# Pairwise interactions of 32 embeddings: TensorE's sums in batches of two rounds in place of three

## The chip, the core and the metric

The kernel runs on one core of a Trainium2 chip. Its time is the device time of one execution in microseconds; the median of three runs is given, and beside it the time of the one execution that the hardware profiler recorded.

## What is computed

For each of 1024 samples, 32 embedding rows of 64 numbers are gathered from 32 tables. For each of the 496 pairs of embeddings a 64x64 matrix of its own gives one number. These, the sum of each embedding and 16 dense features go through three dense layers, all in fp32.

```
e = stack([tbl_f[ids[:, f]] for f in 0..31], axis=1)          # (1024, 32, 64)
z = sum(e, axis=-1)
outer = einsum('bpd,pde,bpe->bp', e[:, II], kernels, e[:, JJ])  # 496 pairs
h = concat([z, outer, dense_ctx], axis=1)
h = relu(h @ W_top1 + b_top1)
h = relu(h @ W_top2 + b_top2)
y = h @ W_top3
```

## The kernel before

**Blocks, pairs and units.** The samples are worked in four blocks of 256 (W). Embeddings are handled two at a time: a pair is two neighbouring embeddings of one block, 16 pairs a block, 64 in all. POOL gathers a pair with four indirect DMAs (L353, 256 in all). TensorE (PE) transposes it (L499), VectorE (DVE) copies the transpose to x2 (L444), and ScalarE (ACT) sums each embedding (L385). Pairs come from the highest number down.

The interactions are cut into 64 units a block, 256 in all. A unit multiplies embeddings with their 64x64 matrices on PE (L530, L532, or L518 for a natural unit) and leaves 128x1024 numbers in one of three slots of t_ps. DVE multiplies a slot with the partner embeddings, and by that frees it. Two units are a round. What remains is a sum over 64 numbers. It is taken in one of two ways:

- In 24 of the 32 rounds of a block DVE writes the product to one of eight slots of prod (L469, L473), and PE sums it with a matrix of ones into z_ps (L549, function sum_round). One round is four matmuls side by side in the columns of the array, each issued as two passes.
- In the other eight, the natural rounds (NAT_ROUNDS), the samples lie on the partitions, DVE writes to one of two slots of prod_nat (L457), and ACT sums it with 16 activations per unit (L416, "reduce" in the list below). The results are transposed into z_ps at the end of a generation ("nat sums", L560).

A block has two generations of 16 rounds. At the end of each, ACT evicts z_ps (L422). Once a block the embedding sums are transposed on PE (L568) and copied twice by ACT (L401, L402).

**The list.** The order of all this is computed beforehand (lines 206 to 249) as a list of pairs, units, sums, reductions and so on, and PE, ACT and DVE each walk through this one list in order and wait on semaphores. A pair is put in when an assumed clock says that its gather has landed. PE's sums are put in batch by batch: BATCHES holds the rounds that PE sums (not the natural ones), A_BATCH at a time within a generation, and a batch goes into the list as soon as SUM_LAG = 3 units stand behind its last round:

```
if batches < len(BATCHES) and units - SUM_LAG >= A_ROUND * (BATCHES[batches][-1] + 1):
    sum_batch()

    if summed < due:
        plan.append(("embedding sums", summed))
```

So the embedding sums of a block can only stand directly behind a batch. At the end, layer 1 of the first half stands ahead of the batches that are left.

**Waits that matter here.** PE's unit s waits until DVE has multiplied unit s - 3 (T_SLOTS) and until the pairs that it needs are copied. DVE's product waits for a free slot of prod (sum_round) or of prod_nat (ACT's reduction two natural units earlier). A pair's transpose waits for its gather, for the copy of the pair before and, behind embedding sums, for ACT's two copies of them, as all share xt_ps. The embedding sums wait for ACT's sums of all 16 pairs of the block. POOL gathers eight pairs ahead.

Of the kernel before, what the change touches and what calls it, by code (L numbers as in the profile page):

```python
# [103 lines left out]
def build(nc, ids, tables, kmat, dense_t, w1, b1, w2, b2, w3, out):  # L104
# [12 lines left out]
    SUM_LAG = 3  # L117
    K_AHEAD = 2
    NAT_LAG = 2
    A_BATCH = 3  # L120

    with ExitStack() as ctx:
        def sb(name, shape, dt=fp32):
# [64 lines left out]
        for gen in range(ALL_GENS):  # L188
            here = [g for g in T_ROUNDS if g // ROUNDS_A_Z == gen]
            BATCHES += [here[k:k + A_BATCH] for k in range(0, len(here), A_BATCH)]  # L190
        T_SUPERS = [s for s in range(BLOCKS * S) if s // A_ROUND % ROUNDS not in NAT_ROUNDS]
# [514 lines left out]
```

How the kernel before makes its waits and increments, by code:

```python
        @block.sync  # L301
        def _(sp):
            def pair_gathered(n):
                sp.wait_ge(s_gather[n % X_SLOTS], GATHERED * (n // X_SLOTS + 1))
            sp.wait_ge(s_ids[0], 16)
            for c in range(K_CHUNKS):
                if c >= K_AHEAD:
                    pair_gathered(c - K_AHEAD)
                sp.dma_start(k_sb[:, c * K_HALF:c * K_HALF + K_HALF], kmat[c]).then_inc(s_k[c], 16)
            sp.wait_ge(s_const, 6)
            for row in (DENSE_ROW, D + DENSE_ROW):
                sp.dma_start(z_sb[row:row + DENSE, LAST_Z, :], dense_t).then_inc(s_dense, 16)
            sp.dma_start(b1_sb[:, :], b1).then_inc(s_small, 16)
            sp.dma_start(b2_sb[:, :], b2).then_inc(s_small, 16)
            sp.dma_start(w3_sb[:, :], w3).then_inc(s_small, 16)
            for zt in range(LAST_Z):
                pair_gathered(NF + 4 + 2 * zt)
                sp.dma_start(w1_sb[:, zt, :], w1[:, zt]).then_inc(s_w, 16)
            pair_gathered(NF + 4 + 2 * LAST_Z)
            sp.dma_start(w1_sb[0:D, LAST_Z, :], w1[0:D, LAST_Z]).then_inc(s_w, 16)
            sp.dma_start(w1_sb[D:PART, LAST_Z, :], w1[0:D, LAST_Z]).then_inc(s_w, 16)
            sp.dma_start(w2_sb[:, :, :].rearrange("p (t k) n -> p t (k n)", t=2), w2).then_inc(s_w, 16)
            sp.wait_ge(s_hact, evicted(len(LAYERS) - 1)[0])
            sp.wait_ge(s_hdve, evicted(len(LAYERS) - 1)[1])
            sp.dma_start(out, y_sb[:, :]).then_inc(s_out, 16)
            sp.wait_ge(s_out, 16)
```

## Time and profile before

| | |
|---|---|
| median of 3 runs | 470.15 us (468.7 to 470.79) |
| the profiled execution | 471.75 us |
| its span, first to last instruction | 469.7 us |
| mean granted TensorE clock | 0.993 |
| busy: PE / DVE / ACT / POOL | 428.6 / 326.2 / 332.7 / 242.7 us |

Read a profile of this kernel by stages. Up to some 43 us the embeddings arrive; from there to 414 us PE alternates between units and sums; the three layers follow. A busy time of PE includes the modelled tails of its matmuls, so the distance from one start to the next tells more. The views used below are the page (busy times, chain of work that ended last), the timeline of single engines, in which equal neighbours are merged (x24 is 24 instructions, three rounds), and a table of stretches.

### The profile page before, as it was taken

What the parts mean: (1) busy time and instruction counts of PE and PEld (TensorE: products, weight loads), DVE (VectorE), ACT (ScalarE), POOL (GpSimd) and SP (SyncE); (2) the same over time, 40 slices, a digit from 0 to 9 for tenths busy, and PEclk for the clock granted to TensorE, in tenths of its full rate; (3) what the DMA queues carried; (4) which work ended last, traced back from release to release, by engine and by line L of the source; (5) the groups of instructions that cost most, each with busy time, mean ns of one, the idle gap of its engine ahead of it and who ended that gap; (6) DMA issues with size and microseconds to landing.
All of it is one profiled execution on the core that took longest, in us unless ns stands there. A gap on an engine that the chain in (4) does not pass through costs nothing.

```text
span 469.7 us, 9786 instructions
## 1 busy us (share of the span) xinstructions
PE 428.6 (91%) x2880; PEld 232.6 (50%) x2880; DVE 326.2 (69%) x333; ACT 332.7 (71%) x2600; POOL 242.7 (52%) x261
## 2 busy tenths in 40 slices
PE   0277999979999998989999999999999999999997
PEld 0144455545655545445654455555645555544432
DVE  2156888867878886878788788888887779730011
ACT  2228798899658997999389989994889699701101
POOL 6777777777777777777777777773000000000000
PEclk9999999998999999989999999999999999999999
DMA  4444444112223211111111111111000000000000
GB/s 161 118 117 147 131 124 123 27 26 50 50 58 87 49 29 28 29 26 27 29 27 27 29 26 30 28 28 17 1 2 1 1 2 1 1 2 0 0 0 0
DMA packets 12214, 19.52 MB, mean 42 GB/s; under 512 B 5089, under 2 KB 5217, under 8 KB 12162
## 3 DMA queue, kind: packets, MB, share of 16 engines
q0 software_dynamic: 8192, 8.40, 9.7%
q1 hardware_dynamic: 3682, 10.36, 6.9%
q8 instruction: 23, 0.38, 0.3%
q10 hardware_dynamic: 288, 0.13, 0.2%
q14 instruction: 29, 0.24, 0.2%
HBM read 18.88 MB, written 0.00 MB: 40 GB/s over the span
## 4 chain that ended last, share of the span: by engine, by line
PE 70%; ACT 10%; issue 7%; DVE 7%; POOL 5%; DMA 1%; DVEq 0%; ACTq 0%; POOLq 0%
PE t_ps L530 26%; PE z_ps L549 17%; PE t_ps L518 10%; ACT prod_nat L416 8%; POOL x_nat L353 5%; PE t_ps L602 4%; DVE prod L473 4%; PE t_ps L615 3%; PE xt_ps L499 3%; PE t_ps L532 2%; PE z_ps L560 2%; DVE prod_nat L457 2%; ACT x_junk L385 2%; PE xt_ps L602 2%; DVE x L444 1%
## 5 line engine op out<-in xcount | busy, mean ns | idle before, releaser
L353 POOL DMA_INDIRECT x_nat<-in_tbl,ids_all x256 | 242.2, 946 | 78.9 <-issue 75.3
L416 ACT ACTIVATE prod_nat<-prod_nat 128x64 f32<-128x64 f32 x1024 | 244.7, 240 | 15.0 <-DVE prod_nat L457 14.7
L473 DVE TENSOR_TENSOR prod<-t_ps,x 128x1024 f32<-128x1024 f32 x176 | 206.2, 1214 | 19.6 <-PE t_ps L532 17.3
L530 PE MATMUL t_ps<-x,k_sb 64*128 64x256 f32 x768 | 197.9, 396 | 12.1 <-DVE prod_nat L457 4.5
L416 ACT ACTIVATION_READ_ACCUMULATOR prod_nat<-prod_nat 128x1 f32 x1024 | 191.0, 187 | 0.0
L532 PE MATMUL t_ps<-x,k_sb 64*128 64x256 f32 x704 | 183.3, 397 | 0.0
L530 PEld LDWEIGHTS t_ps<-x,k_sb 64*128 64x128 f32 x768 | 138.3, 190 | 62.4 <-issue 47.6
L532 PEld LDWEIGHTS t_ps<-x,k_sb 64*128 64x128 f32 x704 | 125.9, 190 | 0.0
L457 DVE TENSOR_TENSOR prod_nat<-t_ps,x_nat 128x1024 f32<-128x1024 f32 x64 | 77.0, 1216 | 21.9 <-PE t_ps L518 14.0
L549 PE MATMUL z_ps<-prod,select 128*32 128x512 f32 x768 | 89.0, 596 | 0.0
L385 ACT ACTIVATE x_junk<-x_nat 128x64 f32<-128x64 f32 x256 | 61.4, 241 | 24.2 <-DMA x_nat<-in_tbl,ids_all 24.1
L518 PE MATMUL t_ps<-k_sb,x 64*128 64x512 f32 x256 | 69.1, 630 | 1.7 <-issue 1.1
L444 DVE COPY x<-xt_ps 128x256 f32<-128x256 f32 x64 | 26.7, 418 | 44.1 <-PE xt_ps L499 44.0
L499 PE MATMUL xt_ps<-ident,x_nat 128*128 128x128 f32 x128 | 28.9, 309 | 23.1 <-DMA x_nat<-in_tbl,ids_all 19.9
L549 PEld LDWEIGHTS z_ps<-prod,select 128*32 128x32 f32 x768 | 21.7, 109 | 55.7 <-issue 36.2
L385 ACT ACTIVATION_READ_ACCUMULATOR x_junk<-x_nat 128x1 f32 x256 | 47.8, 187 | 0.0
L499 PEld LDWEIGHTS xt_ps<-ident,x_nat 128*128 128x128 f32 x128 | 13.6, 146 | 54.5 <-issue 41.0
L518 PEld LDWEIGHTS t_ps<-k_sb,x 64*128 64x128 f32 x256 | 22.9, 190 | 22.3 <-issue 21.6
L484 DVE TENSOR_SCALAR k_sb<-t_ps,b_sb 128x512 f32<-128x512 f32 x5 | 3.7, 750 | 38.1 <-PE t_ps L602 20.9
L422 ACT COPY z_sb<-z_ps 128x512 f32<-128x512 f32 x8 | 4.7, 586 | 31.3 <-PE z_ps L560 31.3
L469 DVE TENSOR_TENSOR prod<-t_ps,x 128x1024 f32<-128x1024 f32 x16 | 19.5, 1218 | 7.2 <-PE t_ps L532 7.2
L371 ACT ACTIVATE k_sb<-t_ps,b_sb 128x512 f32<-128x512 f32 x4 | 2.8, 688 | 25.0 <-PE t_ps L602 14.8
(41 smaller groups left out, 142.5 us busy)
## 6 DMA issues: line engine op xcount, KB each, us to landing
k_sb<-in_kmat SPq DMA_DIRECT2D x16, 512.0 KB, 3.4
x_nat<-in_tbl,ids_all POOLq DMA_INDIRECT x256, 2.5
w_sb<-in_w SPq DMA_DIRECT2D x4, 256.0 KB
w_sb<-in_w SPq DMA_DIRECT2D x1, 512.0 KB
w_sb<-in_w SPq DMA_DIRECT2D x2, 128.0 KB
z_sb<-in_dense_t SPq DMA_DIRECT2D x2, 64.0 KB
ids_all<-in_ids ACTq DMA_DIRECT2D x1, 96.0 KB, 4.0
ids_all<-in_ids ACTq DMA_DIRECT2D x1, 32.0 KB, 1.6
```

Source lines behind the costliest of these rows:

```text
L353: nc.gpsimd.indirect_dma_start(x_nat[:, b % X_BLOCKS, c, D * f:D * f + D], None, tables[f], bass.IndirectOffsetOnAxis(ap=ids_all[:, at:at ...
L385: last = nc.scalar.activation(x_junk[:, n % 2, c, f % 2, :], x_nat[:, b % X_BLOCKS, c, D * f:D * f + D], COPY, accum_out=x_sums[:, b % 2, ...
L416: last = nc.scalar.activation(part, part, COPY, accum_out=z_nat[:, gen % 2, c, k % SUB, row:row + 1])
L444: nc.vector.tensor_copy(x2_of(b)[:, m, :], xt_ps[:, 0:W]).then_inc(s_x2, 1)
L457: nc.vector.tensor_tensor(view(prod_nat[:, q % NAT_SLOTS, :]), view(t_ps[:, s % T_SLOTS, :]), xj, ALU.mult).then_inc(s_prod, 1)
L473: last = nc.vector.tensor_tensor(dst[:, :, at:at + n, :], src[:, :, at:at + n, :], xj, ALU.mult)
L499: last = nc.tensor.transpose(xt_ps[:, c * PART:c * PART + PART], x_nat[:, b % X_BLOCKS, c, 2 * D * m:2 * D * m + 2 * D], ident[:, :])
L518: last = nc.tensor.matmul(t_ps[:, s % T_SLOTS, HB * r:HB * r + HB], x2_of(b)[rows, a, samples], k_sb[rows, k * PART:k * PART + HB], start= ...
L530: nc.tensor.matmul(t_ps[:, s % T_SLOTS, j * W:j * W + W], k_sb[0:D, at], x2_of(b)[0:D, a, :], start=True, stop=True)
L532: last = nc.tensor.matmul(t_ps[:, s % T_SLOTS, HB + j * W:HB + j * W + W], k_sb[D:PART, at], second, start=True, stop=True)
L549: last = nc.tensor.matmul(z_ps[ROWS * c:ROWS * c + ROWS, :], selector(k), prod[:, q % P_SLOTS, c % 2 * HB:c % 2 * HB + HB], start=opens, s ...
L602: last = nc.tensor.matmul(bank(q + r), w1_sb[:, zt, (n + r) * PART:(n + r) * PART + PART], z_sb[:, zt, cols(h)], start=False, stop=(gen == ...
```

## The change

A_BATCH goes from 3 to 2. BATCHES then has 48 entries in place of 32, and the list is computed anew from it, so that sums, pairs, reductions and embedding sums stand at other places between the units. No operation is added or left out.

```diff
     SUM_LAG = 3
     K_AHEAD = 2
     NAT_LAG = 2
-    A_BATCH = 3
+    A_BATCH = 2
```

Between two batches stand now mostly eight units (6 to 11, and three ahead of layer 1), then six or four. Some places of the list, with units and rounds numbered through all blocks:

| | before | after |
|---|---|---|
| first batch | behind unit 10: rounds 0, 1, 3 | behind unit 6: rounds 0, 1 (ahead of pair 6) |
| embedding sums of block 0 | behind unit 42 and rounds 17 to 19 | behind unit 40 and rounds 17, 18 |
| pair 32 | behind the nat sums of generation 2 | ahead of them |
| embedding sums of block 2 | behind unit 154 and rounds 72, 74, 75 | behind unit 152 and rounds 72, 74 |
| last batch | rounds 125 to 127, behind layer 1 | rounds 126, 127, behind layer 1 |

## Rows read from the trace of the kernel before

**Rows 1.** Page, section 1: busy us (share of the span) x instructions

```profile
PE 428.6 (91%) x2880; PEld 232.6 (50%) x2880; DVE 326.2 (69%) x333; ACT 332.7 (71%) x2600; POOL 242.7 (52%) x261
```

**Rows 2.** Page, section 4: the chain that ended last, by engine

```profile
PE 70%; ACT 10%; issue 7%; DVE 7%; POOL 5%; DMA 1%; DVEq 0%; ACTq 0%; POOLq 0%
```

**Rows 3.** Timeline, PE, 397 to 408 us: start us, us, operation; L549 is the sums

```profile
397.00 2.78 PE L549 MATMUL z_ps<-prod,select 128*32 128x512 f32 x24
...
400.67 0.38 PE L530 MATMUL t_ps<-x,k_sb 64*128 64x256 f32 x1
...
401.53 0.38 PE L530 MATMUL t_ps<-x,k_sb 64*128 64x256 f32 x1
...
403.39 0.45 PE L530 MATMUL t_ps<-x,k_sb 64*128 64x256 f32 x1
...
404.52 0.45 PE L530 MATMUL t_ps<-x,k_sb 64*128 64x256 f32 x1
...
407.84 0.64 PE L549 MATMUL z_ps<-prod,select 128*32 128x512 f32 x4
```

**Rows 4.** Timeline, DVE, same stretch; [idle before <- releaser]

```profile
400.88 1.23 DVE L457 TENSOR_TENSOR prod_nat<-t_ps,x_nat 128x1024 f32<-128x1024 f32 x1 [1.70 <-PE t_ps L518]
```

**Rows 5.** Timeline, PE, 220 to 230 us; L499 transposes a pair

```profile
220.25 2.78 PE L549 MATMUL z_ps<-prod,select 128*32 128x512 f32 x24
...
222.96 0.44 PE L499 MATMUL xt_ps<-ident,x_nat 128*128 128x128 f32 x2
...
223.33 0.48 PE L530 MATMUL t_ps<-x,k_sb 64*128 64x256 f32 x1
...
224.29 0.38 PE L530 MATMUL t_ps<-x,k_sb 64*128 64x256 f32 x1
...
228.07 0.44 PE L499 MATMUL xt_ps<-ident,x_nat 128*128 128x128 f32 x2
...
229.51 0.64 PE L549 MATMUL z_ps<-prod,select 128*32 128x512 f32 x4
```

**Rows 6.** Timeline, DVE, around 104, 202 and 300 us

```profile
104.12 1.23 DVE L457 TENSOR_TENSOR prod_nat<-t_ps,x_nat 128x1024 f32<-128x1024 f32 x1 [2.23 <-ACT prod_nat L416]
...
202.26 1.23 DVE L457 TENSOR_TENSOR prod_nat<-t_ps,x_nat 128x1024 f32<-128x1024 f32 x1 [1.49 <-ACT prod_nat L416]
...
300.37 1.22 DVE L457 TENSOR_TENSOR prod_nat<-t_ps,x_nat 128x1024 f32<-128x1024 f32 x1 [1.06 <-ACT prod_nat L416]
```

**Rows 7.** Timeline, ACT, around 94, 182 and 202 us

```profile
94.55 0.36 ACT L401 COPY z_sb<-xt_ps 32x256 f32<-32x256 f32 x1 [1.65 <-PE xt_ps L568]
...
181.63 0.59 ACT L422 COPY z_sb<-z_ps 128x512 f32<-128x512 f32 x1 [2.68 <-PE z_ps L560]
...
182.94 0.26 ACT L416 ACTIVATE prod_nat<-prod_nat 128x64 f32<-128x64 f32 x1
...
202.07 0.24 ACT L385 ACTIVATE x_junk<-x_nat 128x64 f32<-128x64 f32 x1
...
203.02 0.24 ACT L416 ACTIVATE prod_nat<-prod_nat 128x64 f32<-128x64 f32 x1
```

**Rows 8.** Timeline, PE, 205 to 207 us

```profile
205.09 0.58 PE L530 MATMUL t_ps<-x,k_sb 64*128 64x256 f32 x1 [0.32 <-DVE prod L473]
...
206.76 1.98 PE L518 MATMUL t_ps<-k_sb,x 64*128 64x512 f32 x4
```

**Rows 9.** Windows: PE, PEld, DVE, ACT, POOL busy (x), PEclk, DMA share, GB/s

```profile
91.34:110.05 18.71, 15.53 (x102) 8.63 (x100) 13.65 (x14) 17.03 (x140) 14.20 (x15) 0.91 0.17 29
191.89:208.67 16.78, 14.90 (x99) 8.22 (x97) 13.61 (x14) 16.78 (x142) 12.81 (x14) 0.90 0.16 29
```

**Rows 10.** Timeline, PE, the transposes of pairs 3, 6 and 15

```profile
23.98 0.69 PE L499 MATMUL xt_ps<-ident,x_nat 128*128 128x128 f32 x2 [1.51 <-DMA x_nat<-in_tbl,ids_all]
...
38.98 0.44 PE L499 MATMUL xt_ps<-ident,x_nat 128*128 128x128 f32 x2 [0.61 <-DMA x_nat<-in_tbl,ids_all]
...
86.53 0.44 PE L499 MATMUL xt_ps<-ident,x_nat 128*128 128x128 f32 x2
```

## The prediction

> **What bounds the kernel now.** I began with the page. TensorE (PE) is busy for 91% of the span and no other engine for more than 71% [rows 1]; the chain of work that ended last runs through PE for 70%, through ScalarE (ACT) for 10% and through VectorE (DVE) for 7% [rows 2]. So PE is the bound, but a busy PE is a modelled one: where it waits less than a matmul's tail, the page shows no idle time. What it waits for has to be read from the distances between starts, and that is the second view, PE's timeline.
>
> I call the time from the start of one batch of sums to the start of the next an interval; there are 31 of them. Take one late in the run, with no pair of embeddings in it: 397.00 to 407.84, 10.84 us for three rounds and eight units. A unit that waits for nothing is 0.87 us after the one before (400.67 to 401.53), and one that waits for DVE to free a slot of t_ps is 1.13 after it (403.39 to 404.52) [rows 3]. The wait begins at the fifth unit behind the sums: three slots are full by then and DVE's pace rules. On the other side DVE has drained its three slots while PE summed, and stands idle for 1.70 us until the first unit behind the batch is there [rows 4]. So here neither engine is full: PE outruns DVE within the burst, and starves it within the batch. That is what smaller batches can smooth.
>
> An interval in the middle of the run looks otherwise. From 220.25 to 229.51, 9.26 us, lie three rounds (2.71, the distance to the next row), two pairs (0.37 each, 222.96 to 223.33) and six units; 2.71 + 0.74 + 6 x 0.87 = 8.67, and 0.59 is left [rows 5]. Of that, 0.4 is the price of changing from one kind of matmul to another: the unit behind a transpose takes 0.96 (223.33 to 224.29), and a pair, a unit and the way to the sums take 1.44 (228.07 to 229.51), 0.2 more than 0.37 + 0.87 [rows 5]. So only 0.2 us is waiting, and PE is nearly full there.
>
> Then there are three places where ACT holds the others up. DVE waits 2.23, 1.49 and 1.06 us at 104, 202 and 300 us for ACT to have reduced a natural product, as there are only two buffers for these [rows 6]. Behind the second wait TensorE ran at half clock for a while: a unit took 1.67 us (205.09 to 206.76) [rows 8], and the granted clock of that stretch is 0.90; around the first wait it is 0.91 [rows 9], with 0.993 over the run.
>
> **The change, part by part.** Nothing is computed more or less: 96 rounds of sums, 256 units, 64 pairs. What moves is the list that all engines follow: 48 batches of two rounds stand where 32 of three stood, two thirds of them behind six units and the others mostly behind four. No DMA, POOL's 256 gathers among them, is issued elsewhere in its queue. The last unit still goes straight into layer 1 with the last sums behind that, and the tail, some 55 us, stays.
>
> *Intervals without pairs, five of them.* A batch is now 1.81 us (two thirds of 2.71), so DVE's idle 1.70 shrinks to 0.8. Six units then take DVE 6 x 1.13 + 0.8 = 7.6 us, where PE alone would need 1.81 + 6 x 0.88 + 0.2 = 7.3; four units take PE 1.81 + 4 x 0.87 + 0.2 = 5.5, and DVE 5.3. One of the first and half of one of the second make three rounds and eight units: 7.6 + 2.75 = 10.35, against 10.84. Four intervals win 0.5 each and the one with ten units 0.7: 2.7 us.
>
> *Intervals with pairs, 19 ordinary ones.* The one of rows 5 has 0.59 us left over its units, rounds and pairs; the 19 have 0.54 to 1.08, 0.82 on average, each taken from its first sum to the next interval's as there. Of that some 0.45 is switching and 0.37 waiting for DVE. The waiting goes to about 0.05, as a burst ends before the slots are full. Half an extra batch per interval costs 0.1, since a batch brings two switches of about 0.1. That leaves 0.22 each, 4.2 us.
>
> An extra switch is the operation whose price hangs most on reading. The rows give 0.1 (0.96 against 0.87) [rows 5]; what I can exclude is a gain from one, as nothing is left out. The upper end is that the whole of a matmul is exposed at each end of a batch: 0.48 for the unit's first one and 0.64 for the four sums side by side [rows 3, 5]. I take 0.1, because it is read at just such a change. For 16 extra batches this is 3.2 us in all, inside the terms above and below, and 17.9 at the upper end.
>
> The Trainium skill bears on this: "TensorEngine Tiling (Array Packing)", section Key Properties, says that going from one tiling mode to another drains the engine. Units use the array in halves of its rows and sums in quarters of its columns, so by that rule 32 more drains come in. The rows show the drain and make it small, 0.1 us; the upper end is what it would be if nothing of it overlapped.
>
> *The start.* The first batch can now run ahead of pair 6. Today PE stands idle before pair 6 until its gather lands at 38.98, 0.61 us by the record [rows 10], with the last unit's tail some 0.8. That much of the two rounds is free. A second wait, for the copy of pair 8, gets a further unit in front of it and loses 0.6. Together 1.4.
>
> *The three places of ACT.* In block 1 ACT starts its chain with the eviction at 181.63 (idle 2.68 before it), copies the embedding sums, and from 182.94 to 202.07 reduces four natural products and sums four pairs [rows 7]; DVE's product at 202.26 waits for that. In the new list pair 32 stands ahead of that eviction, in ACT's idle 2.68, so the chain is shorter by one pair, 0.95 us (202.07 to 203.02) [rows 7]. PE has also done one more round (0.90) before the unit that waits, in time that is lost today. 1.9 us. In block 0 the embedding sums stand two units and one round earlier. ACT is idle for 1.65 us before them now [rows 7]; in the new list PE arrives first and must wait for ACT's last pair (1.8 us, with nothing but DVE's backlog under it), but ACT's chain behind it then ends about 0.8 earlier and one more round is done: 1.7. At 300 us the same extra round is worth 0.7. Sum 4.3. The clock's dips, 0.8 for the unit of rows 8 and as much again for the next, may go too; that would be 1.5 us per place, 3.1 in all, and I leave it to the range.
>
> *A new wait.* In block 2 the embedding sums also come earlier: PE then waits for ACT's sum of pair 47, some 0.8 us. All units behind it queue on PE, and DVE waits for those. -0.8.
>
> Sum: 2.7 + 4.2 + 1.4 + 4.3 - 0.8 = 11.8 us. The profiled execution took 471.75 us (span 469.7), so 460.0. The median of the three runs shown is 470.15, 1.6 lower, and their spread is 2.1; I keep 460.0.
>
> **The rivals.**
> *Switching eats it (slower).* Without switches the gains are 11.8 + 3.2 = 15.0. If a whole matmul is exposed at both ends of each extra batch, 16 x 1.12 = 17.9 us is paid: 471.75 - 15.0 + 17.9 = 474.7. It decides from 0.94 us a batch on. The rows of the switch speak against it; for it, that short bursts were never seen in this trace. The skill's rule on draining would lead here if it were meant in full.
> *The waits only move (same).* The engines hand work to each other in one fixed order. If PE's wait at the embedding sums is 2 us in each of the three later blocks and pairs run into DVE's queue at other places, the terms of ACT and of the pairs (8.5) go and 3.3 remain: 468.5. For it speaks how evenly loaded the engines are, 326 and 333 us on DVE and ACT [rows 1].
> *Gathers cap it.* POOL's gathers land every 5.0 us (pair 3 at 23.98, pair 6 at 38.98), so pair 15 at 84.0, and it is transposed at 86.53 [rows 10]. Block 0 can win no more than 2.5 us before pair 15. My sum uses about that much; a cap that also bites in the order of pairs costs 3: 463.
> *More than the sum.* Both dips of the clock go (3.1) and DVE's slots never fill in the intervals with pairs: another 2 us. 455.
>
> **How the numbers follow.** The sum as it stands: 0.44. Gathers cap it: 0.12. More: 0.14. Waits only move: 0.17. Switching: 0.13. The first three are faster by over 0.5% (2.35 us, about what a measurement of this kernel can tell from no change), so faster 0.70, same 0.17, slower 0.13. The range reaches below the rival of 455 by the spread of the runs, and up through the case where waits only move: 452 to 472.
>
> **What would show it.** In the new profile sums must stand in groups of 1.81 us, 48 of them; the idle time of DVE for PE behind a batch must be near 0.8 instead of 1.70; PE's units spaced 1.13 must be rare; DVE's waits for ACT near 104 and 202 us shorter, and the clock near 1.00 there. The unit behind a batch should take 0.96. I am wrong if PE's new waits for ACT at the embedding sums exceed 3 us together, if the batch's two ends cost more than 0.2, or if PE waits for gathers in block 0.

## The result and the profile after

The changed kernel takes 463.85 us (median of six, 462.62 to 467.27) where the kernel before takes 470.18 (median of six): a ratio of 0.987, with a 95% interval of 0.984 to 0.991. Forecast were 460.0, a gain of 10.2 from the median; measured are 6.3. The profiled execution took 462.73 us, its span 460.8.

The page of the changed kernel, busy times and chain (of [rows 1, 2]):

```profile
PE 422.0 (92%) x2880; PEld 227.8 (49%) x2880; DVE 325.6 (71%) x333; ACT 332.5 (72%) x2600; POOL 242.3 (53%) x261
...
PE 65%; ACT 24%; issue 3%; DVE 3%; POOL 3%; DMA 1%; DVEq 0%; ACTq 0%
```

The work is the same. ACT's part of the chain has grown from 10% [rows 2] to 24%: the path runs through its reductions for longer than before.

Late in the run the kernel does what it should. PE's timeline, 381 to 389 us, and DVE's, of the changed kernel; six units stand between two batches:

```profile
381.44 1.93 PE L549 MATMUL z_ps<-prod,select 128*32 128x512 f32 x16
383.30 1.13 PE L518 MATMUL t_ps<-k_sb,x 64*128 64x512 f32 x4
384.26 0.38 PE L530 MATMUL t_ps<-x,k_sb 64*128 64x256 f32 x1
...
389.17 0.64 PE L549 MATMUL z_ps<-prod,select 128*32 128x512 f32 x4
```

```profile
384.47 1.22 DVE L457 TENSOR_TENSOR prod_nat<-t_ps,x_nat 128x1024 f32<-128x1024 f32 x1 [0.84 <-PE t_ps L518]
```

DVE's idle time behind a batch is 0.84 us where it was 1.70 [rows 4], and the interval 7.73 us (forecast 7.6). Only one of its six units comes 1.13 us behind the one before. An interval of four units takes 5.51 us, 396.89 to 402.40 (forecast 5.5). The batch itself is 1.86 us from start to start, not 1.81.

PE's timeline shows the new waits, ahead of the embedding sums of blocks 0 and 2, and an old one at the next pair of block 2. Before, PE waited for ACT at three such pairs, 3.19 us in all; now it waits 4.95 us in all:

```profile
92.45 0.39 PE L568 MATMUL xt_ps<-ident,x_sums 128*32 128x128 f32 x2 [1.98 <-ACT x_junk L385]
```

```profile
258.46 0.39 PE L568 MATMUL xt_ps<-ident,x_sums 128*32 128x128 f32 x2 [2.00 <-ACT x_junk L385]
259.82 0.41 PE L499 MATMUL xt_ps<-ident,x_nat 128*128 128x128 f32 x2 [0.97 <-ACT z_sb L402]
```

DVE's waits for ACT have not shrunk but grown: nine of them, 10.7 us in all, where there were eight and 7.9 us ([rows 6] has three of those). Its timeline, six of the nine:

```profile
102.50 1.22 DVE L457 TENSOR_TENSOR prod_nat<-t_ps,x_nat 128x1024 f32<-128x1024 f32 x1 [0.78 <-ACT prod_nat L416]
...
111.09 1.23 DVE L457 TENSOR_TENSOR prod_nat<-t_ps,x_nat 128x1024 f32<-128x1024 f32 x1 [1.05 <-ACT prod_nat L416]
...
195.89 1.22 DVE L457 TENSOR_TENSOR prod_nat<-t_ps,x_nat 128x1024 f32<-128x1024 f32 x1 [1.39 <-ACT prod_nat L416]
...
205.44 1.23 DVE L457 TENSOR_TENSOR prod_nat<-t_ps,x_nat 128x1024 f32<-128x1024 f32 x1 [2.34 <-ACT prod_nat L416]
...
293.87 1.23 DVE L457 TENSOR_TENSOR prod_nat<-t_ps,x_nat 128x1024 f32<-128x1024 f32 x1 [1.79 <-ACT prod_nat L416]
...
303.41 1.22 DVE L457 TENSOR_TENSOR prod_nat<-t_ps,x_nat 128x1024 f32<-128x1024 f32 x1 [1.77 <-ACT prod_nat L416]
```

To see where the time came from, take the start of the nat sums (L560) at the end of each generation, from PE's timeline of both kernels; each column is the distance to the mark before:

| up to the end of | gen. 0 | 1 | 2 | 3 | 4 | 5 | 6 | layer 1 starts | end |
|---|---|---|---|---|---|---|---|---|---|
| before | 81.6 | 52.0 | 46.8 | 51.8 | 48.1 | 48.3 | 46.1 | 38.6 | 56.4 |
| after | 81.1 | 48.6 | 46.4 | 48.8 | 49.0 | 48.1 | 44.8 | 38.5 | 55.6 |

Most of the 8.9 us lies in generations 1 and 3, and generation 4 is slower. Where layer 1 starts, the changed kernel has summed one round more (its last batch is of two, not three), so what generation 7 wins shows in the last column. TensorE's half clock has part in the 8.9 us: the profiled execution of before was granted 0.993 with one dip in generation 1 and one in 3, that of after 1.00. Executions of the same clock compare better. At 1.00 the spans are 466.8 to 467.0 us for the kernel before and 460.7 to 460.8 for the changed one: 6.2 us are the change's own.

### The profile page after: what moved, and what is told of

It is laid out like the page before. It is cut to its first block, busy times and chain, and to the rows that moved or that the text cites. A ratio compares the mean times of both kernels' runs of the same rounds, so it can differ in the third digit from the quotient of the medians.

```text
span 460.8 us, 9786 instructions
## 1 busy us (share of the span) xinstructions
PE 422.0 (92%) x2880; PEld 227.8 (49%) x2880; DVE 325.6 (71%) x333; ACT 332.5 (72%) x2600; POOL 242.3 (53%) x261
## 4 chain that ended last, share of the span: by engine, by line
PE 65%; ACT 24%; issue 3%; DVE 3%; POOL 3%; DMA 1%; DVEq 0%; ACTq 0%
PE t_ps L530 26%; ACT prod_nat L416 20%; PE z_ps L549 14%; PE t_ps L518 8%; PE t_ps L602 4%; ACT x_junk L385 4%; POOL x_nat L353 3%; PE t_ps L615 3%; PE xt_ps L499 3%; PE z_ps L560 2%; PE xt_ps L602 2%; DVE prod_nat L457 1%; PE t_ps L532 1%; DVE prod L473 1%; PE z_ps L602 1%
## 5 line engine op out<-in xcount | busy, mean ns | idle before, releaser
L530 PE MATMUL t_ps<-x,k_sb 64*128 64x256 f32 x768 | 192.8, 391 | 8.1 <-DVE x L444 4.1
L532 PE MATMUL t_ps<-x,k_sb 64*128 64x256 f32 x704 | 178.2, 391 | 0.0
L549 PE MATMUL z_ps<-prod,select 128*32 128x512 f32 x768 | 92.4, 598 | 0.0
L518 PE MATMUL t_ps<-k_sb,x 64*128 64x512 f32 x256 | 68.1, 620 | 1.7 <-issue 1.3
L499 PE MATMUL xt_ps<-ident,x_nat 128*128 128x128 f32 x128 | 28.8, 308 | 20.8 <-DMA x_nat<-in_tbl,ids_all 19.8
L549 PEld LDWEIGHTS z_ps<-prod,select 128*32 128x32 f32 x768 | 20.0, 109 | 53.6 <-issue 32.4
L499 PEld LDWEIGHTS xt_ps<-ident,x_nat 128*128 128x128 f32 x128 | 13.4, 145 | 53.8 <-issue 40.7
L518 PEld LDWEIGHTS t_ps<-k_sb,x 64*128 64x128 f32 x256 | 21.7, 185 | 21.5 <-issue 20.2
```

What stands on the lines that cost most here:

```text
L499: last = nc.tensor.transpose(xt_ps[:, c * PART:c * PART + PART], x_nat[:, b % X_BLOCKS, c, 2 * D * m:2 * D * m + 2 * D], ident[:, :])
L518: last = nc.tensor.matmul(t_ps[:, s % T_SLOTS, HB * r:HB * r + HB], x2_of(b)[rows, a, samples], k_sb[rows, k * PART:k * PART + HB], start= ...
L530: nc.tensor.matmul(t_ps[:, s % T_SLOTS, j * W:j * W + W], k_sb[0:D, at], x2_of(b)[0:D, a, :], start=True, stop=True)
L532: last = nc.tensor.matmul(t_ps[:, s % T_SLOTS, HB + j * W:HB + j * W + W], k_sb[D:PART, at], second, start=True, stop=True)
L549: last = nc.tensor.matmul(z_ps[ROWS * c:ROWS * c + ROWS, :], selector(k), prod[:, q % P_SLOTS, c % 2 * HB:c % 2 * HB + HB], start=opens, s ...
```

## The experiments

Spans and clocks below are of single executions; ratios are against the kernel before on the same chip. Its median was 470.0 to 470.3 us on each of them, so the medians of different runs are set side by side.

**1. Embedding sums behind a later batch.**

```diff
-                    if summed < due:
+                    if summed < due and units >= due_at + 4:   # due_at: units when the block's last pair went in
```

> Batches of two, as in the changed kernel (463.85 us), but the embedding sums stand behind the first batch that comes at least four units after the block's last pair, in place of one to three units (blocks 0 and 2 change, 1 and 3 do not). My theory: TensorE's new waits of 1.98 and 2.00 us for ScalarE's sums of pairs 15 and 47 are a loss that the change brought with it. They go, and the time falls by 2 to 4 us, to about 460.5. Rival: ScalarE's chain of reductions binds in block 0 anyway, so that TensorE stands at another place instead; then only block 2 gains and the time is 462 to 464.

464.41 us, ratio 0.985 (0.981 to 0.989): no gain to be told from the changed kernel. In block 2 the edit works: generation 4 takes 47.4 us, not 49.0. In block 0 the wait came back at a pair, because ACT now had two reductions to do ahead of its copies:

```profile
101.73 0.66 PE L502 MATMUL xt_ps<-ident,x_nat 128*128 128x128 f32 x2 [2.93 <-ACT z_sb L405]
```

The rival holds in kind; the median is 0.4 us above its range, with a clock of 0.993 to 0.996. The operation has a window: too early and PE waits for ACT's sums of the last pair, too late and the next pair waits for ACT's copies.

**2. Batches of two in the last block only.**

```diff
+            size = 2 if gen >= 3 * GENS else A_BATCH      # A_BATCH = 3
-            BATCHES += [here[k:k + A_BATCH] for k in range(0, len(here), A_BATCH)]
+            BATCHES += [here[k:k + size] for k in range(0, len(here), size)]
```

> Batches of two only in the last block, of three in blocks 0 to 2. There are nearly no pairs there and ScalarE does not hold anything up, so this is the gain of the smoother alternation of TensorE and VectorE alone. My theory: five intervals at 0.5 to 0.7 us and about one more in the block's first half, 2.7 to 3.3 us in all, 467 us against 470.2; VectorE's idle time behind a batch 0.85 us against 1.70. Rival: the gain of the change lies wholly in ScalarE's chains and in the clock of blocks 0 to 2; then this is 470 us.

467.89 us, ratio 0.993 (0.990 to 0.996). At full clock the span is 464.4 us against 466.9: 2.5 us. DVE's timeline has idle times of 0.84 and 0.85 us behind batches of two in the last block:

```profile
389.25 1.23 DVE L458 TENSOR_TENSOR prod_nat<-t_ps,x_nat 128x1024 f32<-128x1024 f32 x1 [0.84 <-PE t_ps L519]
...
404.71 1.22 DVE L474 TENSOR_TENSOR prod<-t_ps,x 128x1024 f32<-128x1024 f32 x1 [0.85 <-PE t_ps L533]
```

The smoother alternation is real and has nearly the size that was forecast (2.7).

**3. Batches of one.** A_BATCH = 1.

> Batches of one round, 96 of them. If an extra batch costs 0.2 us (two changes of the kind of matmul at 0.1), 48 more cost 9.6 us over the changed kernel and give back what VectorE still makes TensorE wait (some 0.2 us in the intervals of six units, about 5 us in all): 466 to 470 us. If an extra batch costs 1.1 us, the price of the rival of the prediction, the time is above 500 us.

471.28 us, ratio 1.001 (0.999 to 1.003): a little above the range given for 0.2 us a batch, and far from that for 1.1. It also has three waits at the embedding sums, 4.8 us in all, and one of 0.97 at a pair, so it does not measure the price cleanly; run 10 comes nearer.

**4. The changed kernel with three buffers for natural products.**

```diff
-    NAT_SLOTS = 2
+    NAT_SLOTS = 3
```

> The changed kernel with three buffers prod_nat in place of two. VectorE's seven waits for ScalarE in it add up to 9.9 us of idle VectorE and some 6 us of lost time on TensorE. My theory: these are what is left to win in blocks 0 to 2, and a third buffer takes most of them: 458 to 460 us. Rival: ScalarE is the slowest engine over these whole stretches, a deeper buffer only moves the wait to the next place; then 462 to 464.

461.78 us, ratio 0.980 (0.974 to 0.986). DVE waits for ACT no more at all, and generations 3 and 5 take 46.5 and 45.7 us, 2.3 and 2.4 less than in the changed kernel. Yet the median falls by 2.1 only. PE waits at the embedding sums as before (1.98 and 2.01 us), and behind them this kernel runs at half clock: in the profiled execution the granted clock is 0.69 from 92 to 96 us and 0.50 from 260 to 264. Its four executions were granted 0.985 to 0.996, and at 0.996 the span was 457.2.

**5. The kernel before with three buffers.** The same edit, with A_BATCH = 3.

> The kernel before (batches of three) with three buffers prod_nat. With the run of the changed kernel with three buffers (461.78 us) this tells what the batches are worth where ScalarE's reductions hold nobody up. My theory: batches and buffers are two separate causes; the third buffer takes VectorE's 7.9 us of waiting for ScalarE, 3 to 4 us of the time, 466 to 467.5 us, and the batches are then worth another 5. Rival: most of the change's gain in blocks 0 to 2 was that ScalarE's chain got out of the way; then this kernel comes to 462 to 464 us by itself and the batches add next to nothing.

463.9 us, ratio 0.987 (0.983 to 0.990), every execution at full clock. This is in the rival's range. The third buffer alone takes 6.2 us off, about as much as the change, and with it the change adds only 2.1, part of it lost to the lower clock of run 4. But the rival's reason is not the right one: in the changed kernel ACT's chain did not get out of the way, as DVE waits longer for it than before, and runs 8 and 11 show that the batches add more once the waits at the embedding sums are gone too.

**6. Batches of three in the first generation only.** `size = 3 if gen == 0 else 2`, at the place of run 2.

> Batches of two, but of three in the first generation (rounds 0 to 15, up to some 81 us). The prediction gave the early first batch 1.4 us and the three intervals behind it 0.66. The traces of before and after differ by only 0.5 us at the end of that generation. My theory now: the early batch wins nothing, because it pushes pair 6 back by 1.0 us and unit 11 then starts at the same time as before; this kernel is within 1 us of the changed one (463 to 465). Rival: it wins the 2 us that were forecast and something else loses them; then this is 466.

465.08 us; all four executions were granted 0.993, with spans of 463.1 to 463.4, and the changed kernel at 0.993 has 463.1. The total compares more than the start, as the edit also moves pairs 31 and 47 in the list; but the first generation by itself takes 81.2 us here, 81.1 in the changed kernel and 81.6 in the kernel before. The early first batch wins next to nothing. PE's timeline of the changed kernel shows why, and the line by itself is that of the kernel before:

```profile
37.09 1.93 PE L549 MATMUL z_ps<-prod,select 128*32 128x512 f32 x16
...
40.01 0.44 PE L499 MATMUL xt_ps<-ident,x_nat 128*128 128x128 f32 x2
...
41.78 0.45 PE L530 MATMUL t_ps<-x,k_sb 64*128 64x256 f32 x1 [1.34 <-issue]
...
46.82 0.48 PE L530 MATMUL t_ps<-x,k_sb 64*128 64x256 f32 x1 [1.43 <-DVE x L444]
```

```profile
46.80 0.48 PE L530 MATMUL t_ps<-x,k_sb 64*128 64x256 f32 x1 [0.52 <-DVE x L444]
```

Pair 6 is transposed 1.03 us later than before (38.98 [rows 10]). Three products and the copy of pair 7 follow on DVE one after the other, so unit 11 starts at 46.82 where it started at 46.80. Before, three rounds were summed by then, now two.

**7. Embedding sums placed by themselves.** Behind the 3rd unit after the last pair in block 0 and the 5th in block 2; blocks 1 and 3 unchanged.

```diff
+    EMB_LAG = [3, 5, 5, 6]
...
-                    if summed < due:
-                        plan.append(("embedding sums", summed))
+                if summed < due and units >= due_at + EMB_LAG[summed]:
+                    plan.append(("embedding sums", summed))
```

> The changed kernel with the embedding sums placed by themselves, behind the 3rd unit after the block's last pair in block 0 and the 5th in block 2, not behind a batch (blocks 1 and 3 stay). ScalarE has its sums of pairs 15 and 47 ready there. My theory: the waits of 1.98 and 2.00 us are lost time, and so is the half clock that TensorE falls to behind such a wait in some of the executions; span at full clock 458.5 us against 460.8, median 460 to 461.5. Rival: as with the embedding sums behind a later batch, TensorE waits at the next pair for ScalarE's copies, and the median stays at 464.

461.29 us, ratio 0.981 (0.977 to 0.985); at full clock the span is 457.8 against 460.8. Both waits are gone, and so is the one at the pair behind them. Generation 4 takes 46.1 us, where the kernel before had 48.1.

**8. Both.** EMB_LAG of run 7 and NAT_SLOTS = 3, A_BATCH = 2.

> Both: embedding sums placed by themselves, and three buffers prod_nat, with batches of two. If both causes are separate, their gains over the changed kernel add up: 463.85 - 2.1 (third buffer) - 3 = 458.5 to 459. If ScalarE is simply the slowest engine over these stretches, the second adds nothing to the first: 461.5.

452.66 us, ratio 0.964 (0.959 to 0.968): 11 us better than the changed kernel, and 17 than the one before. The two edits are worth more together (11.2) than one by one (2.6 and 2.1). The page: the chain of this kernel has hardly anything but PE in it, and the clock is full in every slice.

```profile
PEclk9999999999999999999999999999999999999999
...
PE 91%; POOL 3%; issue 2%; DVE 2%; DMA 1%
```

**9. Batches of three, both other causes taken away, embedding sums early.** Run 8 with A_BATCH = 3 and EMB_LAG = [3, 4, 4, 7].

> Batches of three, with both other causes taken away: three buffers prod_nat, and the embedding sums behind the 3rd or 4th unit after a block's last pair, so that neither they nor the next pair wait. Against the same kernel with batches of two (452.66 us) it is the worth of the batches alone. My theory: the prediction's terms for the intervals (2.7 + 4.2 us) and the one round more that is done before ScalarE's waits were about right or too small, and the change lost its gain to the embedding sums and to ScalarE; then this is 459 to 461.5 us. Rival: what made 452.66 is the pair of other edits alone, and batches of three reach 453 to 455.

475.0 us, ratio 1.010 (1.006 to 1.013), outside both. I had put the embedding sums ahead of a batch instead of behind it, too early for ACT:

```profile
93.04 0.61 PE L571 MATMUL xt_ps<-ident,x_sums 128*32 128x128 f32 x2 [3.00 <-ACT x_junk L388]
93.58 0.79 PE L533 MATMUL t_ps<-x,k_sb 64*128 64x256 f32 x1
...
94.17 0.63 PE L533 MATMUL t_ps<-x,k_sb 64*128 64x256 f32 x1
...
94.59 0.63 PE L533 MATMUL t_ps<-x,k_sb 64*128 64x256 f32 x1
```

PE waits 3.00 and, in block 1, 2.34 us, and in block 2 3.07 us at the pair behind the embedding sums. Behind the first wait the passes of a unit follow one another at 0.42 us (94.17 to 94.59) instead of 0.22: half clock. Its six executions were granted 0.982 to 0.993. As a control for the batches this run failed, but it prices the mistake: 11 us over run 5.

**10. Batches of one, both other causes taken away.** Run 8 with A_BATCH = 1.

> Batches of one round with both other causes taken away: 48 batches more than in the kernel of 452.66 us. The traces give 0.145 us at the head of a batch beyond 0.855 a round (1.00, 1.86 and 2.71 us for one, two, three), and 0.1 each before and behind it, 0.33 in all. TensorE is nearly full in the kernel with batches of two, so nearly all of it must show: 48 x 0.33 = 15.8 us less some 4 us of waiting for VectorE that goes, 464 to 466. If a batch costs the 0.2 us of the prediction, 458 us.

462.7 us, ratio 0.984 (0.982 to 0.987), 10.0 more than run 8; I had expected 11 to 13. This list still has two waits for ACT that run 8 has not, 0.97 us at a pair of block 0 and this one in block 1:

```profile
184.84 0.41 PE L502 MATMUL xt_ps<-ident,x_nat 128*128 128x128 f32 x2 [1.90 <-ACT z_sb L405]
```

So each of the 48 batches more costs 0.15 to 0.21 us net, by whether these 2.9 us are taken off. PE's timeline shows the gross price:

```profile
374.71 1.06 PE L552 MATMUL z_ps<-prod,select 128*32 128x512 f32 x8
375.71 1.13 PE L521 MATMUL t_ps<-k_sb,x 64*128 64x512 f32 x4
```

One round takes 1.00 us from start to start, two 1.86 (381.44 to 383.30 above), three 2.71 [rows 5]: 0.855 a round and 0.145 a batch. With the 0.09 of the unit in front and of the one behind (0.96 us from start to start in place of 0.87), a batch costs 0.33 us. 48 of them are 15.8 us. What is left after subtracting the measured difference, 5.8 to 8.7 us, I put down to PE waiting less for DVE; the waits were not added up.

**11. The control again, embedding sums late.** Run 9 with EMB_LAG = [5, 5, 7, 7].

> Batches of three and three buffers prod_nat again, the embedding sums now placed late, not early: behind the 5th unit after the last pair in blocks 0 and 1, the 7th in blocks 2 and 3, where ScalarE's sums of the last pair are done. The kernel with batches of three and early embedding sums (475.0 us) had waits of 3.00 and 2.34 us in front of them and half clock behind. My theory: those waits made it slow, not the batches as such; without them this kernel is at or a little under the one with the sums behind a batch (463.9 us), 461.5 to 464, and batches of two are worth the 9 to 11 us from there to 452.66. Rival: batches of three suffer from any free placement; then it is above 468.

463.3 us, ratio 0.984 (0.979 to 0.988), all executions at full clock. So batches of three do not suffer from a free placement, only from a bad one. Between this kernel and run 8 lie 10.6 us. It still has three waits at the pair behind the embedding sums (0.63, 1.25 and 0.97 us), which run 8 has not. If these are taken off in full, some 8 us are the batches' own, and 10.6 if not at all.

## Why the forecast came out as it did

The direction was right, and so was the mechanism between PE and DVE that the last block shows; the size was forecast at 10.2 us and is 6.3. The range, 452 to 472, held the time, but it also held the 470.18 of no change at all, so that says little. Of the signs named beforehand, DVE's idle time (0.84), the unit behind a batch (0.96) and the clock of the profiled execution came as foreseen. DVE's waits for ACT near 104 us are 1.83 in place of 2.23, but near 202 us they are 3.73 in place of 1.49. And the signs of being wrong came: PE's new waits at the embedding sums are 3.98 us together, more than the 3 allowed, and a batch costs 0.33 and not 0.2. PE also waits once for a gather in block 0 behind pair 3, 0.32 us at 44.95. Point by point:

*Intervals without pairs, 2.7 us.* Run 2, which changes the whole last block, has 2.5 at full clock. About right.

*Intervals with pairs, 4.2 us.* Too much for the changed kernel. Generation 2, which has no wait at embedding sums and hardly one for ACT (DVE, 0.45 us before and none after), won 0.4 in its four or so intervals, 0.1 each instead of 0.22. The term of the sum that was mis-sized is the batch: priced at 0.2 us, it costs 0.33. I had scaled 2.71 by two thirds and so lost the 0.145 at its head. For 16 extra batches that is 5.3 us instead of 3.2, 2.1 of what is missing. But generation 2 is the low end: where nobody waits for ACT, this term and the start together come to about their forecast (below).

*The start, 1.4 us.* Wrong; run 6 has nothing. The step took a wait of PE as free time. It was free only on PE: DVE's chain of three products and a copy behind pair 6 was the path, and the batch pushed that.

*The three places of ACT, 4.3 us.* Partly wrong. Generation 1 won 3.4 us and generation 3 won 3.0; about 1.4 of each is the dip of the clock that the profiled execution of before had there (generation 3 takes 50.4 us in the profile of run 2, which has the same list there and no dip, against 51.8). That leaves 2.0 for block 0 (forecast 1.7 and 0.7 for its ordinary intervals) and 1.6 for block 1 (1.9 and 0.4). In block 2, where 0.7 and three ordinary intervals were forecast, generation 5 won 0.14: with PE faster, DVE waits there for ACT three times (0.78, 1.79, 1.77) where it waited twice (0.79, 1.06). As I read it, ACT's chain of reductions is as long as before and starts at the same event. One more round done ahead of a wait is no gain if the chain behind it goes on to the end of the generation.

*The new wait, 0.8 us.* The mechanism was right, the size wrong: 2.00 us ahead of the embedding sums of block 2, and the 0.97 at the next pair stayed. Generation 4 lost 0.9 net. The wait of 1.8 in block 0 was foreseen and is 1.98. The sum charged nothing for it, and in this kernel that was nearly so: run 7, where it is gone, takes 48.4 us for generation 1 and not 48.6, as DVE still waits for ACT there. What I had not foreseen is what comes behind such a wait, the clock (below).

*The clock.* I left its dips to the range as a gain of up to 3.1. On average they were no gain. The six executions of the changed kernel were granted 1.00 three times, 0.993 once and 0.989 twice, with spans of 460.7 to 465.5; the kernel before had 0.993 to 1.00. In the profile of before the dips lie behind DVE's waits for ACT: the granted clock is 1.00 up to 104 and 204 us, then 0.79 to 108 and 0.66 to 208. The profiled execution of the changed kernel has none, so where its others have them is not recorded; runs 4 and 6, with about the same waits at the embedding sums, dip behind those. Run 7 has no such wait and was still granted 0.996 three times out of four.

*The rivals.* Slower, by the price of switching: refuted by runs 3 and 10, 0.33 gross where 0.94 decides. Waits only move: this is what happened to a part of the gain. As the kernel stands, the batches are worth 6.3 us. With the two waits and DVE's waits for ACT taken out, they are worth 8 to 10.6 (runs 8 and 11). The same marks in four more runs, run 4 at a mean clock of 0.989 and the others at 1.00:

| up to the end of | gen. 0 | 1 | 2 | 3 | 4 | 5 | 6 | layer 1 starts | end |
|---|---|---|---|---|---|---|---|---|---|
| run 11, three | 81.4 | 47.8 | 46.8 | 48.8 | 48.1 | 47.1 | 46.1 | 38.6 | 56.4 |
| run 8, two | 80.9 | 46.3 | 46.4 | 46.5 | 46.1 | 45.7 | 44.8 | 38.5 | 55.5 |
| run 7, two | 81.1 | 48.4 | 46.4 | 48.8 | 46.1 | 48.1 | 44.8 | 38.5 | 55.5 |
| run 4, two | 80.8 | 49.4 | 46.4 | 46.5 | 51.9 | 45.7 | 44.8 | 38.5 | 55.6 |

From run 11 to run 8, generations 0 to 5 win 8.1 us, 5.3 if run 11's 2.85 us of waits at pairs are taken off; 5.6 were forecast for the intervals with pairs and the start. The rest wins 2.3, where 2.7 were forecast for the intervals without pairs. So these terms were together of about the right size where ACT holds nobody up. I take it that what the changed kernel lacks lies mainly at ACT; this rests on taking off the waits in full, and the embedding sums of blocks 0 and 2 stand at other places in the two lists.

Gathers cap it: pair 15 was transposed at 87.11, 3 us behind its gather; they did not. More than the sum: no.

Run 8 gains more than runs 4 and 7 add up to, and the table says where. Against the changed kernel it wins 2.3 us in generation 1, 2.3 in generation 3, 2.9 in generation 4 and 2.4 in generation 5. Run 4 alone wins the same in generations 3 and 5, and run 7 alone the same in generation 4. Run 4 loses 2.9 in generation 4 and 0.8 in generation 1, where its clock is low. What stays open is generation 1: run 7 alone wins 0.2 there at full clock, and how much of run 8's 2.3 the third buffer would bring by itself at full clock was not measured.

## What to carry to other kernels

Where two engines alternate through a few buffers, the batch that breaks the alternation should be no longer than the buffers bridge: with three buffers, DVE stood idle for 1.70 us behind a batch of 2.71 us and for 0.84 behind one of 1.86, so here the idle time fell by as much as the batch. Behind a batch of 1.00 us (run 10) it is still 0.57, so the next step down gives less. Price a smaller batch by timelines of at least two sizes, as the head of a batch does not scale. When one list orders several engines, look for each operation that was tied to the place of a batch (here the embedding sums): moving the batch moves it too, it has a window of its own, and waiting there can cost more than its length: PE waits for ACT 5.8 us longer in run 9 than in run 11, and its span, with a lower clock, is 12.1 us longer. Before counting an engine's wait as free time, ask who is next behind what you push back.

## What the runs showed of the hardware that I had not expected

TensorE can fall to half clock behind a single wait of about 2 us in an otherwise full stretch, and does not always. Two kernels with nearly the same wait ahead of the embedding sums of block 0 (1.98 us after, 2.21 in run 6), in a table of stretches: PE, PEld, DVE, ACT, POOL busy, granted clock, DMA share, GB/s. First the changed kernel, then run 6.

```profile
92.00:96.00 4.00, 3.55 (x24) 2.26 (x26) 2.05 (x3) 3.42 (x26) 3.09 (x4) 1.00 0.17 32
96.00:100.00 4.00, 4.00 (x34) 2.06 (x36) 4.00 (x5) 4.00 (x35) 3.08 (x4) 1.00 0.16 30
```

```profile
92.00:96.00 4.00, 3.39 (x14) 1.74 (x16) 1.56 (x2) 3.42 (x25) 3.08 (x4) 0.72 0.15 27
96.00:100.00 4.00, 4.00 (x34) 3.12 (x30) 3.08 (x3) 4.00 (x36) 3.00 (x4) 0.85 0.17 28
```

TensorE moves between 2.4 and 1.2 GHz, so the 0.72 and 0.85 are means over a stretch at full and at half clock. The wait alone does not decide it even for one list: from 204 to 208 us, behind a wait of DVE for ACT of 1.49 us before and 1.48 in run 2, the kernel before was granted 0.66 and run 2 1.00. The half clock of run 9 (its passes above, 0.42 us apart) lies behind a wait of 3.00 us. By the spans of the changed kernel, a granted clock of 0.993 costs 2.3 us over 1.00 and one of 0.989 costs 4.6. The Trainium skill, "TensorE: Matmul & The Clock Gate", section "HAM oscillation — how this bites in real kernels", describes waits for DMA between bursts of matmuls that bring the clock down again each time; here it falls behind a wait for another engine, and only in some executions: the six of the changed kernel were granted 1.00 to 0.989 with one and the same list. A median of few runs of such a kernel moves by 1% with the clock alone, and kernels are better compared at the same granted clock.
